# Projection stage of a graph-attention layer on host-transposed rows and weights, with keys spread first and values stored by head

**Trace summary.** How to read it: one execution, slowest core, us unless ns; L and a number is a source line. 1 busy time by engine, 2 the same in 40 slices (tenths; PEclk the granted TensorE clock), 3 DMA queues, 4 the chain that set the end, 5 groups by cost and what they waited for, 6 DMA issues and landing times. The chain is left out here.

```text
span 2370.4 us, 51682 instructions
## 1 busy us (share of the span) xinstructions
PE 2304.9 (97%) x20336; PEld 1801.7 (76%) x20336; DVE 1817.4 (77%) x3636; ACT 1912.1 (81%) x2735; POOL 1075.3 (45%) x735
## 2 busy tenths in 40 slices
PE   7889999999999999999799999999999999989997
PEld 4568888888888888888588888888888888766665
DVE  2378888888888888888588888888888888635454
ACT  3269999999999999999699999999999999922221
POOL 5255555555555555542755555555555553000000
PEclk9989999999999999999899999999999999999999
DMA  8932222222333222248433222222322221301110
GB/s 247 309 91 84 84 86 86 85 86 86 86 85 86 86 86 85 86 110 172 118 90 86 81 84 83 86 86 85 86 83 84 81 86 50 92 21 54 54 35 18
DMA packets 177945, 217.21 MB, mean 92 GB/s; under 512 B 34896, under 2 KB 103760, under 8 KB 177200
## 3 DMA queue, kind: packets, MB, share of 16 engines
q1 hardware_dynamic: 175808, 207.82, 30.8%
q0 software_dynamic: 1904, 6.16, 0.9%
HBM read 182.46 MB, written 23.07 MB: 87 GB/s over the span
## 5 line engine op out<-in xcount | busy, mean ns | idle before, releaser
L747 DVE CUSTOM_DVE_ANT_0 exps<-score_ps,mask 128x1024 f32<-128x1024 f32 x1024 | 1227.5, 1218 | 63.6 <-POOLq L148 18.7
L140 POOL TENSOR_SCALAR mask<-adj_part 128x512 bf16<-128x512 int32 x512 | 980.1, 1924 | 278.4 <-DMA adj_part<-in_adj 261.2
L719 ACT ACTIVATE exps<-exps,neg_max 128x2048 f32<-128x2048 f32 x512 | 1021.7, 1999 | 23.6 <-DVE neg_max L758 23.6
L636 PE MATMUL turn_ps<-ident,exps 128*128 128x128 f32 x8192 | 1001.4, 275 | 4.3 <-ACT exps L719 2.5
L636 PEld LDWEIGHTS turn_ps<-ident,exps 128*128 128x128 f32 x8192 | 921.7, 142 | 82.3 <-ACT exps L719 4.1
L706 ACT ACTIVATE turned_sb<-turn_ps 128x512 f32<-128x512 f32 x1536 | 822.1, 598 | 131.2 <-PE turn_ps L636 131.2
L612 PE MATMUL score_ps<-k_stack,q_stack 128*128 128x512 f32 x2048 | 642.2, 425 | 26.4 <-DVE part_max L747 17.1
L656 PE MATMUL ctx_ps<-turned_sb,v_sb 128*32 128x256 f32 x8192 | 468.6, 381 | 0.0
L612 PEld LDWEIGHTS score_ps<-k_stack,q_stack 128*128 128x128 f32 x2048 | 338.9, 191 | 117.8 <-issue 61.1
L656 PEld LDWEIGHTS ctx_ps<-turned_sb,v_sb 128*32 128x32 f32 x8192 | 253.0, 110 | 200.6 <-issue 46.3
L768 DVE COPY turned_sb<-turn_ps 128x512 f32<-128x512 f32 x512 | 353.2, 690 | 39.3 <-PE turn_ps L636 11.2
(11 more groups left out here) (77 smaller groups left out, 695.5 us busy)
## 6 DMA issues: line engine op xcount, KB each, us to landing
adj_part<-in_adj SPq DMA_DIRECT2D x496, 256.0 KB, 2.8
q_stack<-q_halves SPq DMA_DIRECT2D x256, 64.0 KB, 2.4
q_halves<-halves SPq DMA_DIRECT2D x16, 512.0 KB, 6.9
k_stack<-direct SPq DMA_DIRECT2D x64, 128.0 KB, 4.6
k_stack<-k_halves SPq DMA_DIRECT2D x16, 512.0 KB, 9.4
adj_part<-in_adj POOLq DMA_DIRECT2D x16, 256.0 KB, 5.6
x_rows<-in_x SPq DMA_DIRECT2D x8, 512.0 KB, 7.1
k_halves<-halves SPq DMA_DIRECT2D x8, 512.0 KB, 5.8
```

Of the source, the lines that this page charges most:

```text
L140: nc.gpsimd.tensor_scalar(mask[buf][:, c * CONV:(c + 1) * CONV], adj_part[c % 2][:, :], 0.0, MASKED, ALU.is_equal, ALU.mult).then_inc(adj_ ...
L636: last = nc.tensor.transpose(turn_ps[n % TURN_BANKS][:, j * P:(j + 1) * P], part[:, kt * P:(kt + 1) * P], ident[:, :])
L719: nc.scalar.activation(exps[s][:, cols], exps[s][:, cols], ACT.Exp, bias=neg_max[:, b, s:s + 1], scale=1.0, accum_out=half_sums[:, b, half ...
L747: nc.vector.tensor_tensor_reduce(out=exps[s][:, part_of(u, k)], in0=score_ps[s][:, :], in1=mask[u // GROUP % 2 * PAIRED + s][:, k * WIDE:( ...
```

**Starting point.**

| what | value |
|---|---|
| time, median of 3 runs | 2375.76 us (2371.97 to 2379.56) |
| profiled execution: its time, and its span | 2372.11 us, 2370.4 us |
| TensorE matmul busy | 2304.9 us, 97% |
| ScalarE busy | 1912.1 us, 81% |
| VectorE busy | 1817.4 us, 77% |
| GpSimd busy | 1075.3 us, 45% |
| mean granted TensorE clock | 0.988 |

**Task.**

```python
mask = adj.astype(float32) + eye(n)
q = (h @ Wq.T + bq).reshape(n, 8, 32)            # k and v in the same way
scores = einsum('nhd,mhd->hnm', q, k) / sqrt(32)
scores = where(mask[None] == 0, -1e9, scores)
attn = softmax(scores, axis=-1)
ctx = einsum('hnm,mhd->nhd', attn, v).reshape(n, 256)
h1 = layer_norm(h + ctx @ Wo.T + bo, ln1_g, ln1_b)
ff = relu(h1 @ W1.T + b1) @ W2.T + b2            # 256 -> 1024 -> 256
h2 = layer_norm(h1 + ff, ln2_g, ln2_b)
```

**Modification.** The host now also passes x transposed, and passes all six weight matrices transposed; x as it was is still used by the third stage. The first stage keeps all eight blocks of transposed rows on chip, and loads the weights in the layout that the matmuls take, so its transposes and copies go; the third stage's weight transposes go as well. For each pair of blocks the first key item of both blocks is now projected first and its spreading is issued ahead of the pair's other stores; query and key products rotate through four PSUM banks, not two. The first stage no longer waits for its stores at its end: attention's first score waits for the spread keys, and the first write into memory that the stage used waits for the other stores. Values are kept, stored and reloaded by head, so that a head's reload is one run of 2 KB in each partition, and the reloads stand at other places of the queue. Value stores move from GpSimd's queue to SyncE's, and several loops are unrolled.

```diff
-    v_late = nc.dram_tensor("v_late", (N, P), fp32, kind="Internal").ap()
+    v_late = nc.dram_tensor("v_late", (GROUP, P, TILES, DK), fp32, kind="Internal").ap()
...
-        v_sb = sb("v_sb", [P, TILES, P])
+        v_sb = sb("v_sb", [P, GROUP, TILES, DK])
...
+            x_cols = sb("x_cols", [P, KB, N])
             direct = sb("direct", [P, 2, 2 * BANK], fp32r)
-            w_ps = [bank(f"w_ps{i}") for i in range(2)]
-            x_ps = [bank(f"x_ps{i}") for i in range(2)]
-            qk_ps = [bank(f"qk_ps{i}") for i in range(2)]
+            sb("late_pad", [P, 640])
+            V_RING = 4
+
+            halves = [[sb(f"halves{i}_{o}", [P, 2, BANK], fp32r) for o in range(3)] for i in range(2)]
+            v_staged = sb("v_staged", [P, GROUP, V_RING * SUB, DK])
+            QK_BANKS = 4
...
+                def load_w(w, a):
+                    sp.dma_start(w_cols[w][:, :, :], a.rearrange("(c p) n -> p c n", p=P)).then_inc(w_in[w], 16)
+
+                def load_x(b):
+                    sp.dma_start(x_cols[:, :, b * BANK:(b + 1) * BANK],
+                                 x_cols_dram[:, b * BANK:(b + 1) * BANK].rearrange("(c p) n -> p c n", p=P)
+                                 ).then_inc(x_in[b], 16)
+
...
+                def spread_keys(i):
+
+                    sp.wait_ge(low_ready, key_item(i, 1) + 1)
+                    for r in range(STACK):
+                        for h in range(GROUP):
+                            sp.dma_start(k_stack[h][r * DK:(r + 1) * DK, ds(2 * i * BANK, 2 * BANK)].bitcast(fp32),
+                                         direct[h * DK:(h + 1) * DK, K_HALF[r], :].bitcast(fp32)
+                                         ).then_inc(direct_stored, 16)
+
+                def store_halves(i, par, o):
+                    b = 2 * i + par
+                    w, g = HALF_OF[o]
+                    sp.wait_ge(low_ready, half_item(i, par, o) + 1)
+                    sp.dma_start((k_halves, q_halves)[w][:, g * P:(g + 1) * P, ds(b * BANK, BANK)].rearrange(
+                        "r p n -> p r n"), halves[par][o][:, :, :].bitcast(fp32)).then_inc(halves_stored[par], 16)
+
+                def store_v(b):
+                    sp.wait_ge(v_ready, 2 * b + 2)
+                    sp.dma_start(v_late[:, :, b * SUB:(b + 1) * SUB, :].rearrange("h p t d -> p h t d"),
+                                 v_staged[:, :, ds(b % V_RING * SUB, SUB), :]).then_inc(v_stored, 16)
+
+                for i in range(PAIRS):
+                    if i < PAIRS - 1:
+                        load_x(2 * i + 2)
+                        load_x(2 * i + 3)
+                    spread_keys(i)
                     for par in range(2):
...
+                        for o in range(len(HALF_OF)):
+                            store_halves(i, par, o)
+                        store_v(2 * i + par)
+                    if i == 0:
+
+                        sp.wait_ge(halves_stored[0], 16 * len(HALF_OF))
+                        for tile in range(EARLY):
+                            load_q(sp, 0, tile, tile)
...
+                def project(n, w, f, b):
+
+                    if n >= QK_BANKS:
+                        pe.wait_ge(low_ready, n - QK_BANKS + 1)
                     for c in range(KB):
...
+                        last = nc.tensor.matmul(qk_ps[n % QK_BANKS][:, :], w_cols[w][:, c, f * P:(f + 1) * P],
+                                                x_cols[:, c, b * BANK:(b + 1) * BANK],
+                                                start=(c == 0), stop=(c == KB - 1))
+                    last.then_inc(qk_done, 1)
...
+                pe.wait_ge(w_in[0], 16)
+                for i in range(PAIRS):
                     for par in range(2):
+                        pe.wait_ge(x_in[2 * i + par], 16)
+                        project(key_item(i, par), 0, 0, 2 * i + par)
+                    if i == 0:
+                        pe.wait_ge(w_scaled, 1)
+                    for par in range(2):
+                        for o, (w, f) in enumerate(HALF_OF):
+                            project(half_item(i, par, o), w, f, 2 * i + par)
+                        if i == 0 and par == 0:
+                            pe.wait_ge(w_in[2], 16)
+                        values(2 * i + par)
...
+                def values(b):
+                    if b >= V_RING:
+                        dve.wait_ge(v_stored, 16 * (b - V_RING + 1))
+                    for k in range(2):
+                        dve.wait_ge(v_done, 2 * b + k + 1)
+                        for g, (to, at) in enumerate(((v_sb, b), (v_staged, b % V_RING))):
+                            last = nc.vector.tensor_tensor(
+                                to[:, :, ds(at * SUB + 2 * k, 2), :].rearrange("p h s d -> p s h d"),
+                                v_ps[k][:, :].rearrange("p (s g h d) -> p s g h d", s=2, g=GROUPS, h=GROUP)[:, :, g],
+                                bias_v[:, :, g * P:(g + 1) * P].rearrange("p s (h d) -> p s h d", h=GROUP), ALU.add)
+                        last.then_inc(v_ready, 1)
+
...
-                    sp.dma_start(v_sb[:, :, h * DK:(h + 1) * DK],
-                                 v_late[:, h * DK:(h + 1) * DK].rearrange("(t p) d -> p t d", p=P)
-                                 ).then_inc(v_in[h], 16)
+                    sp.dma_start(v_sb[:, h, :, :], v_late[h]).then_inc(v_in[h], 16)
 
...
+                for par in range(2):
+                    sp.wait_ge(halves_stored[par], 16 * 3 * BLOCKS // 2)
+                sp.wait_ge(v_stored, 16 * BLOCKS)
                 for pair in range(2, PAIRS_IN_ALL):
 
                     load_tile(PAIRED * pair)
                     if pair == TURN:
                         load_k(0)
                     if pair == TURN + 1:
+                        load_v(2)
                         load_v(3)
                     load_tile(PAIRED * pair + 1)
                     if pair == TURN:
                         load_k(1)
-                        load_v(0)
                     store_pair(pair - 2)
                     if pair == TURN:
+                        load_v(0)
                         load_k(2)
                         load_v(1)
                         load_k(3)
-                        load_v(2)
 
...
                     h, pair_buf = u % GROUP, u // GROUP % 2 * PAIRED
+                    if u == 0 and k == 0 and s == 0:
+                        pe.wait_ge(direct_stored, 16 * STACK * GROUP * BLOCKS // 2)
...
+                        if v == 0 and k == 0 and f == 0:
+
+                            for par in range(2):
+                                act.wait_ge(halves_stored[par], 16 * 3 * BLOCKS // 2)
+                            act.wait_ge(v_stored, 16 * BLOCKS)
...
-                turn_pair(wo_rows, 0, turn_ps[0])
                 turn_ctx(0, 0, True)
-                pe.wait_ge(wt_copied, 1)
                 project(0)
-                for n, (f0, bank) in enumerate(zip(range(0, FB, 2), other_banks)):
-                    turn_pair(w1_rows, f0, bank)
...
-        a = _np.ascontiguousarray(inputs[name])
+        a = inputs[name[:-2]].T if name == "x_T" else inputs[name]
+        if name.startswith("L0_gnn_W"):
+            a = a.T
```

More of the change, by code:

```diff
@@ L12, in build_gnn_layer @@
     N, D = x.shape
-    FF = W1.shape[0]
+    FF = W1.shape[1]
     P = 128
@@ L86, in build_gnn_layer @@
             sb, _, _ = allocators(shared)
-            w1_rows = sb("w1_rows", [P, FB, D])
-            w2_rows = sb("w2_rows", [P, KB, FF])
-            wo_rows = sb("wo_rows", [P, KB, D])
+            wo_cols = sb("wo_cols", [P, KB, D])
+            w1_cols = sb("w1_cols", [P, KB, FF])
+            w2_cols = sb("w2_cols", [P, FB, D])
             rows_of = {k: sb(f"row_{k}", [P, D]) for k in row_names}
@@ L114, in build_gnn_layer @@
         xr_in = [sem(f"xr_in{i}") for i in range(2)]
+        halves_stored = [sem(f"halves_stored{i}") for i in range(2)]
+        direct_stored = sem("direct_stored")
+        v_stored = sem("v_stored")
         def load_q(sp, g, tg, buf):
@@ L161, in build_gnn_layer @@
             bias_v = sb("bias_v", [P, 2, D])
[L162 to L166, removed]
+            x_cols = sb("x_cols", [P, KB, N])
             direct = sb("direct", [P, 2, 2 * BANK], fp32r)
-            w_ps = [bank(f"w_ps{i}") for i in range(2)]
-            x_ps = [bank(f"x_ps{i}") for i in range(2)]
-            qk_ps = [bank(f"qk_ps{i}") for i in range(2)]
+            sb("late_pad", [P, 640])
[3 more added lines that the diff above has]
+            QK_BANKS = 4
+            qk_ps = [bank(f"qk_ps{i}") for i in range(QK_BANKS)]
             v_ps = [bank(f"v_ps{i}") for i in range(2)]
-            w_in = sem("w_in")
+            w_in = [sem(f"w_in{w}") for w in range(3)]
             bias_in = sem("bias_in")
             bias_scaled = sem("bias_scaled")
+            w_scaled = sem("w_scaled")
             ident_zeroed = sem("ident_zeroed")
             ident_ready = sem("ident_ready")
[L178 to L182, removed]
```

(180 more changed lines are left out.)

45 lines of the change are left out of this document (6 added, 39 removed).

**Estimate beforehand.** Attention, nearly all of the span, was taken as bound by TensorE with its work kept; 20 + 17 + 4 = 41 us off 2375.76 gave 2335 us. No range was given beyond a slower end of 2385 us.

**After the run.** Faster: a run takes 0.91% less time than it did.

The changed kernel takes 2353.49 us (median of 4, 2350.95 to 2359.81); the kernel before, run beside it, takes 2377.66 us. The ratio is 0.9909 with a 95% interval of 0.9895 to 0.9922: faster by 24.2 us, where 41 us were forecast. The profiled execution of the changed kernel has a span of 2349.2 us, 21.2 us under that of before.

A forecast was written before the change was run, and what follows sets the result against it.

The forecast's parts named there:

- First stage: Start of the kernel up to attention's first score: that score moves from 122.55 to about 102 us, 20 us less.
- Stores running on: End of the first stage: the final wait for stores goes, part of the 9.31 us TensorE sat there; within the 20 us.
- The turn: Between attention's head groups: VectorE's 18.67 us wait for a late mask goes nearly whole with values by head, 17 us.
- Third stage: After attention: four groups of weight transposes, like the one of 1.04 us, leave the path with their copies, 4 us.
- The slower case: Running-on stores delay the second tile pair's adjacency loads and masks, the turn keeps its wait, unrolled code adds waits: 2385 us.

**Why the prediction was right in direction and wrong in size.**

The main cause of the measured outcome: the change takes work from TensorE and ScalarE, but the two places that matter most are paced by DMA, which moves nearly the same bytes as before (217.24 against 217.21 MB in the whole kernel). When half of the query and key products were left out of the changed kernel as well, 24.1 us of TensorE's work, the first score of attention came no earlier (116.5 against 112.8 us). What the 24.2 us come from is mostly shorter waits for DMA: 9.7 us at the first stage and 8.8 at the turn of the 21.2 us between the two traces. The forecast named the right three places and sized each of them at about twice what it gave: 20, 17 and 4 us against 9.7, 8.8 and 2.3 in the traces.

**First stage, 20 us forecast, 9.7 measured.** The step that failed: the first score was put at about 102 us, somewhat above TensorE's 89.9 us of products, since transposes, waits for weights and for spread keys, and the final wait for stores were to come off; DMA was to hold the pace only in part. DMA holds nearly all of it. From 20 to 112 us the DMA engines are busy without a gap (a share of 1.03, against 0.98 in the kernel before). With half of the query and key products left out (63.0 us of them down to 38.9), the first score came at 116.5 us, against 112.8 with all of them, and the kernel took 2359.1 us, none the faster for it. With half of the key spreading left out, 4.2 MB, it came at 97.05 us and the kernel took 2338.8 us. So 97 us is about what the engines could do (TensorE was then busy for 74.4 of the 77 us from 20 to 97 us), and the difference to 112.8 is key spreading, which runs at 200 to 250 GB/s where the other transfers reach about 400. The forecast named the bytes and put no rate or time to them. One of the waits that were to come off grew: ScalarE's wait for spread keys rose from 13.0 to 24.4 us. Of the 9.7 us that were gained some 5.3 are the stores that are no longer awaited, as the next paragraph shows. The other 4.4 go with DMA engines that are filled sooner: from 0 to 40 us they moved 266 instead of 224 GB/s, and the first key spreading was issued at 16.74 instead of 28.11 us. Whether the missing transposes or the order of the keys did that is not shown, since no run parts them.

**Stores running on.** That they leave the stage's end was right, but it is worth less than the 9.31 us that TensorE had waited there: 6.99 us remain. The trace shows why: SyncE goes on issuing the last stores until 112.2 us, 6.4 us after TensorE's last value product, and only then the next stage begins at 112.6 us. With the stores awaited again the first score came at 120.9 us and the kernel took 7.4 us more by the medians. In that trace the first score came 5.9 us after the last issue, in the changed kernel 0.6 us; so the running-on stores earn about 5.3 us. In the kernel before it came 2.7 us after: most of the 9.31 us was the queue still issuing, and that part stays.

**The turn, 17 us forecast, 8.8 measured.** The mechanism was right: the mask is late because the adjacency parts queue behind reloads, and values by head shorten that. Put alone on the kernel before, the layout by head with its new places of the reloads took the wait from 18.67 to 11.1 us and the time from 2376.8 to 2370.0 us; whether the layout or the places did it is not shown. Of the 8.8 us a part may be luck of the trace: the wait that is left is 9.2 us here, but 12.7 to 13.6 us in three other traces with the same turn. The size was off in two ways. A value reload was priced like an adjacency part, 2.8 us, though it has twice the bytes (512 against 256 KB); it now lands after 8.4 us. And the time to landing, 13.7 us in the kernel before, was read as the reload's own cost, so that four were to save 40 us of queue; it also holds the wait behind the 8.4 MB of key loads, which the change leaves alone. With half the key loads left out the wait for a mask vanished and the kernel took 2347.7 us; with all value reloads left out 4.0 us of the wait remained, at 2348.8 us.

**Third stage, 4 us forecast, 2.3 measured.** The weight transposes did leave, but not all of their time did: in the stretch from the last folding product of attention to the first feed-forward product, 24.2 us before and 21.9 after, TensorE now idles 1.84 us until VectorE has read the bank for the next block, where it used to turn weights.

**The slower case,** that running-on stores make the second pair's masks late, did not show: VectorE has no wait for a mask from the first score to 1000 us, and from 140 to 300 us TensorE is busy for the whole 160.

Open: why the first stage takes 5 us more in some traces, and why the turn's wait is 9.2 us in one and about 13 in others, with the same code there.

**What to carry to other kernels.**

Before work is taken off an engine, read whether the stage's DMA share is 1.0 and at which rate each kind of transfer moves; the stage then costs about the bytes divided by those rates, and only what leaves that sum pays. Here 4.2 MB of key spreading at 225 GB/s make 18.6 us, as an estimate, and leaving them out brought the first score 15.8 us forward. A time from issue to landing is not a transfer's cost when the queue is full: take bytes and the rate of the stretch. A barrier between stages waits for the queue to accept the last issue, even where nobody waits for the data: here attention began 0.6 us after that issue, and TensorE had been idle for 6.99 us.

**What was not expected of the hardware.**

Transfers into 32 rows at a time moved 200 to 250 GB/s with all DMA engines busy, those over 128 rows about 400. So a DMA share of 1.0 went with either rate. With work left out TensorE was slower at what was left: with half the products its mean granted clock from 20 to 112 us was 0.83 (of 2.4 GHz) and a product took 740 ns, against 0.94 (0.93 to 0.94 in three more traces of the same stage) and 645 ns; it had sat idle for 40.0 instead of 16.1 us before these products.
